# Two-layer attention and feed-forward kernel: first-layer transfers spread over the turns, and half of the last feed-forward begun inside the attention

## The edit

In the first layer, each row's key parts are written to DRAM once per part (6 transfers a row instead of 12), and three transfers per half tile, not one, build each key tile from them. The large weights are loaded in 10 transfers, two per turn from turn 0, where 4 transfers stood ahead of the turns. The zero fills go two per turn over 8 turns, each over a slice of every expert's places, where they went four per turn over 4 turns; a row's scatter waits only for the slices up to its own. Rows are chosen and scattered in other batches and turns. The fills of the key and value tiles with ones move from GpSimd, ahead of the value copies, to VectorE, inside the expert loop.

In the second attention, `LEAD` is 7 in place of 5 and some side pieces move to other steps. After the last maxima, 20 steps of the last two turns take rows 0 to 3 of the feed-forward in five pieces each: statistics, normalisation, turning, first product and its eviction (by VectorE, two banks), and breakpoint with place. Two rows' Gelus and row 0's interpolation stand in the turn that finishes the last row. The feed-forward has four sets of tiles, laid over tiles that are free by then, and its loop does the rest: interpolation and second product of all rows, and the first half of rows 4 to 7. On VectorE `below_and_place`, `between` and `row_out` hold, unchanged, the passes that stood in the old loop (breakpoint and place, interpolation, output).

```diff
     PARTS = [(0, 2), (1, 1), (2, 0), (0, 1), (1, 0), (0, 0)]
+    RUNS = [(0, 3, 0), (3, 2, 1), (5, 1, 2)]
     SETS = 4
...
     assert UNITS == STEPS
-    LEAD = 5
-    OT_AT, ONT_AT, WO_AT, MT_AT = (1, 2), 4, 5, 12
+    LEAD = 7
+    OT_AT, ONT_AT, WO_AT, MT_AT = (1, 3), 5, 7, 11
...
-        return (1, 3, 5) if t < -1 else (7, 10, 14)
-    BATCHES = [(0, 2), (2, 4), (4, 6), (6, 7), (7, 8)]
+        return (1, 3, 5) if t < -1 else (5, 9, 13)
+    BATCHES = [(0, 2), (2, 4), (4, 5), (5, 6), (6, 7), (7, 8)]
     CHOSEN_AT = {last + 3: k for k, (_, last) in enumerate(BATCHES[:-1])}
-    SENT_AT = {5: [0], 6: [1], 7: [2], 8: [3], 9: [4], 10: [5, 6]}
+    SENT_FIRST = {6: 0, 7: 1, 8: 3}
+    SENT_LAST = {7: 2, 8: 4, 9: 5, 10: 6}
     UB, YB, PB = 4, 4, 3
...
+        def in_parts(ap):
+            return [ap[:, a * FC * S:(a + 1) * FC * S].rearrange("p (j s) -> p j s", j=FC) for a in range(4)]
+        def one_part(ap):
+            return ap.rearrange("p (j s) -> p j s", j=FC)
         ff = [[t0, hm, t2, yl, yr],
...
+              in_parts(v_all[:].rearrange("p r k d -> p (r k d)"))
+              + [one_part(qsts[0][:].rearrange("p g s -> p (g s)").bitcast(F32))],
+              in_parts(ew1[:].rearrange("p e h -> p (e h)"))
+              + [one_part(qsts[1][:].rearrange("p g s -> p (g s)").bitcast(F32))],
+              in_parts(ew2[:].rearrange("p e j c -> p (e j c)"))
+              + [one_part(w1_pair[:].rearrange("p a h -> p (a h)"))]]
+        ufs = [y[:, 0] for y in yin]
+        ufTs = [y[:, 1].rearrange("p i d -> p (i d)") for y in yin]
...
+        AHEAD, PIECES = 4, 5
+        def ahead(t, m):
+            q = (t - (B - 2)) * STEPS + m - (STEPS - LEAD)
+            return divmod(q, PIECES) if 0 <= q < AHEAD * PIECES else (None, None)
+        fh_early = ring("hidden2_early", [banks(0), banks(1)], [(r, o) for r in range(AHEAD) for o in range(2)])
+        fh = ring("hidden2", [banks(0, 2), banks(3, 2)], list(range(AHEAD, B)))
+        ufTr = ring("turned2", [banks(2)], list(range(B)))
         for_out = ring("out2", [banks(5), banks(6)], list(range(B)))
...
             sp.dma_start(b2_pad[0:1, :], f_b2.rearrange("(a d) -> a d", a=1)).then_inc(biases_in, 16)
-            for dst, src in ((ew1[:], e_w1.rearrange("e c h -> c e h")),
-                             (ew2[:], e_w2.rearrange("e (j p) c -> p e j c", p=P)), (fw1[:], f_w1),
-                             (fw2[:], f_w2.rearrange("(j p) c -> p j c", p=P))):
-                sp.dma_start(dst, src).then_inc(late_in, 16)
+            late = [(ew1[:, e:e + 2], e_w1[e:e + 2].rearrange("e c h -> c e h")) for e in range(0, E, 2)]
+            late += [(ew2[:, e:e + 2], e_w2[e:e + 2].rearrange("e (j p) c -> p e j c", p=P)) for e in range(0, E, 2)]
+            late += [(fw1[:], f_w1), (fw2[:], f_w2.rearrange("(j p) c -> p j c", p=P))]
             def clear(z):
...
                     sp.wait_ge(zeros_set, 1)
-                rows = E * ROOM // ZCHUNKS
-                sp.dma_start(xs[z * rows:(z + 1) * rows].rearrange("(p r) d -> p (r d)", p=P), zeros)\
-                  .then_inc(xs_cleared, 16)
+                sp.dma_start(xs.rearrange("(e z p r) d -> z e p (r d)", e=E, z=ZCHUNKS, p=P // E)[z], zeros)\
+                  .then_inc(xs_cleared[z // 2], 16)
             def key_stack(b, o):
-                sp.dma_start(ksts[b % SETS][64 * o:64 * o + MASKROW].rearrange("p g k -> p (g k)"), kd[b, o])\
-                  .then_inc(kst_in[b % SETS].sem, 16)
+                for r, n, slot in RUNS:
+                    row = 64 * o + DK * r
+                    sp.dma_start(ksts[b % SETS][row:row + DK * n].rearrange("p g k -> p (g k)"),
+                                 kd[b, o, DK * slot:DK * (slot + n)]).then_inc(kst_in[b % SETS].sem, 16)
...
                     load_ctx(t + 1)
-                if t < ZTURNS:
-                    for z in range(t * ZCHUNKS // ZTURNS, (t + 1) * ZCHUNKS // ZTURNS):
+                if r0 is not None:
+                    sp.wait_ge(*k_low.upto(r0))
+                    for slot in range(3):
+                        for o in range(2):
+                            sp.dma_start(kd[r0, o, DK * slot:DK * (slot + 1)].rearrange("d (g k) -> (d g) k", k=K),
+                                         kparts[r0 % 2][64 * o:64 * (o + 1), slot])\
+                              .then_inc(kd_written[r0 % 2].sem, 16)
+                    for dst, src in late[2 * t:2 * (t + 1)]:
+                        sp.dma_start(dst, src).then_inc(late_in, 16)
+                if 1 <= t <= B:
+                    for z in range(2 * (t - 1), 2 * t):
                         clear(z)
-                if t == 6:
-                    sp.wait_ge(xs_cleared, 16 * ZCHUNKS)
-                    for qst in qsts:
+                if t == B + 1:
+                    for qst in qsts[1:]:
                         for o in range(2):
                             mask_row(qst, o, onerow, S)
-                if r0 is not None:
-                    sp.wait_ge(*k_low.upto(r0))
-                    for r, (_, kp) in enumerate(PARTS):
-                        for o in range(2):
-                            sp.dma_start(kd[r0, o, DK * r:DK * (r + 1)].rearrange("d (g k) -> (d g) k", k=K),
-                                         kparts[r0 % 2][64 * o:64 * (o + 1), 2 - kp])\
-                              .then_inc(kd_written[r0 % 2].sem, 16)
...
                     key_stack(b, o)
+                if n == 28:
+                    for r in range(B):
+                        sp.wait_ge(xs_cleared[r], 16 * 2)
+                    for o in range(2):
+                        mask_row(qsts[0], o, onerow, S)
                 if n == 29:
...
                 r0, _, _, r3 = stages0(t)
+                if t in SENT_FIRST:
+                    send(SENT_FIRST[t], (0,))
                 if r3 is not None:
                     power("x1", r3).then_inc(rstd_ready["x1"].sem, 1)
+                if t in SENT_FIRST:
+                    send(SENT_FIRST[t], (1,))
                 if r0 is not None:
...
                         base(r0 + 1)
-                for r in SENT_AT.get(t, []):
-                    if r == 0:
-                        pool.wait_ge(xs_cleared, 16 * ZCHUNKS)
-                    send(r)
+                if t in SENT_LAST:
+                    send(SENT_LAST[t])
             send(B - 1)
...
             pool.wait_ge(*routed.upto(2 * NT - 1))
-            for kst in ksts:
-                pool.memset(kst[:], 1.0).then_inc(stacks_set, 1)
-            for v in vsts:
-                pool.memset(v[:], 1.0).then_inc(stacks_set, 1)
...
                 b, f, c = stages1(t)
+                if c is not None and c >= 2:
+                    add_experts(c)
+                    layer_input(c)
                 if 1 <= t < B - 1:
...
                 if c is not None and c >= 2:
-                    add_experts(c)
-                    layer_input(c)
                     if c + 2 < B:
...
                     query_parts(c)
-            for t in TURNS2:
-                a = stages2(t)[0]
-                if a is not None:
-                    power("x3", a).then_inc(rstd_ready["x3"].sem, 1)
+            for r in range(B):
+                power("x3", r).then_inc(rstd_ready["x3"].sem, 1)
...
                 copy(oraw[:, g], ov.slot((b, g))).then_inc(ov.free((b, g)), 1)
+            def gelus(r):
+                _, left, _, yl, yr = ff[r % 4]
+                a.wait_ge(*left_ready.upto(r))
+                if r >= 4:
+                    a.wait_ge(*for_out.filled(r - 4))
+                a.activation(yl[:], left[:], ACT.Gelu, bias=below[:, 0:1])
+                a.activation(yr[:], left[:], ACT.Gelu, bias=above[:, 0:1]).then_inc(gelu_ready.sem, 1)
...
                             raw_out(f, GROUPS - 1)
-                        if m == ONT_AT:
+                        if t == B and m in (OT_AT[0], WO_AT):
+                            gelus((OT_AT[0], WO_AT).index(m))
+                        if m == ONT_AT + 1:
                             a.wait_ge(*misc.filled(("onT", f)))
...
                             .then_inc(misc.free(("mT", t + 1)), 1)
-                    if c is not None and m == query_steps(t)[1]:
+                    if c is not None and m == query_steps(t)[1] + 1:
                         a.wait_ge(*misc.filled(("vT", c)))
                         copy(vT[:], misc.slot(("vT", c))[:, 0:S]).then_inc(misc.free(("vT", c)), 1)
...
+            for r in range(B):
+                n, g = r + AHEAD, r + 2
+                if n < B:
+                    a.wait_ge(*ufTr.filled(n))
+                    copy(ufTs[n % 2][:], ufTr.slot(n)[:, 0:S]).then_inc(ufTr.free(n), 1)
+                    a.wait_ge(*fh.filled(n))
+                    a.wait_ge(*place_ready.upto(n - AHEAD))
                     for j in range(FC):
-                        last = a.activation(ff[r % 2][0][:, j], fh.slot(r)[:, j * S:(j + 1) * S], ACT.Identity,
```

(185 more changed lines are left out.)

44 lines of the change are left out of this document (2 added, 42 removed).

## What the kernel has to compute

```python
x = x + _L0_xattn_ref(_layernorm(x), ctx, q_w, k_w, norm_w, gate_w, gate_b)   # one head, causal over x, all of ctx, gated
x = x + _L0_ffn_ref(_layernorm(x), router_w, w1, w2)                          # 8 experts, top 2, hidden 512, exact gelu
x = x + _L1_xattn_ref(_layernorm(x), ctx, ctx, w_q, w_k, w_v, w_o, mask)      # 16 heads of 8 channels
x = x + _L1_ffn_ref(_layernorm(x), w1, b1, w2, b2)

def _L1_ffn_ref(x, w1, b1, w2, b2):
    h = float2fix(x @ w1 + b1, 8)          # rounded to multiples of 1/256
    h = pwlin_gelu_basic(h, 8, 8)          # straight lines between 33 breakpoints of gelu on [-4, 4]
    h = float2fix(h, 8)
    return float2fix(h @ w2 + b2, 8)
```

## Baseline

| | |
|---|---|
| median of 3 runs | 612.71 us (612.08 to 613.64) |
| the profiled execution: its time, its span | 614.3 us, 611.8 us |
| TensorE matmul busy | 448.3 us (73%) |
| VectorE busy | 406.2 us (66%) |
| ScalarE busy | 289.5 us (47%) |
| GpSimd busy | 194.9 us (32%) |
| chain that ended last, by engine | PE 35%, DVE 29%, SPq 12%, POOL 8%, issue 7%, ACT 5% |
| mean granted TensorE clock | 0.866 |

### Its profile

The page is one execution under the profiler, slowest core; times in us unless marked ns, Lnnn a source line. Parts: engine busy times, 40 slices in busy tenths (PEclk is TensorE's granted clock), DMA queues, the critical chain, the costliest instruction groups (busy, mean ns, idle before and its releaser), DMA issues.

```text
span 611.8 us, 10917 instructions
## 1 busy us (share of the span) xinstructions
PE 448.3 (73%) x3546; PEld 281.6 (46%) x3546; DVE 406.2 (66%) x984; ACT 289.5 (47%) x554; POOL 194.9 (32%) x321
## 2 busy tenths in 40 slices
PE   3966989871291999904989989889898885565554
PEld 2654766661191899901123333333343332454444
DVE  3744777855239263215988899998999502498993
ACT  1433444420260456600037777777777883452530
POOL 6423337447339000045473444624200000001100
PEclk9978999986596899965558999999999897788976
DMA  6976653401220278112111122303210000000000
GB/s 200 350 227 225 222 136 88 111 24 43 70 68 23 66 138 175 52 50 59 36 29 27 33 54 48 79 20 80 50 33 3 3 3 1 0 9 19 17 9 17
DMA packets 44581, 44.36 MB, mean 73 GB/s; under 512 B 5855, under 2 KB 38254, under 8 KB 43758
## 3 DMA queue, kind: packets, MB, share of 16 engines
q1 hardware_dynamic: 42118, 39.28, 24.4%
q0 software_dynamic: 2048, 4.20, 2.4%
q10 hardware_dynamic: 360, 0.16, 0.1%
HBM read 19.80 MB, written 20.38 MB: 66 GB/s over the span
## 4 chain that ended last, share of the span: by engine, by line
PE 35%; DVE 29%; SPq 12%; POOL 8%; issue 7%; ACT 5%; DMA 2%; POOLq 0%; ACTq 0%; DVEq 0%
DVE mx L1124 12%; PE ps L1404 6%; SPq L501 6%; PE ps L1417 5%; PE ps L1516 5%; PE ps L1457 4%; POOL routed_dram L603 4%; ACT pT L815 3%; DVE wa L1102 2%; PE ps L1441 2%; SPq L466 2%; PE ps L1552 2%; SPq L472 2%; POOL rstd_x L588 2%; PE ps L1561 2%
## 5 line engine op out<-in xcount | busy, mean ns | idle before, releaser
L1124 DVE TENSOR_REDUCE mx<-ps 128x1 f32<-128x512 f32 x256 | 160.4, 684 | 15.4 <-PE ps L1441 13.2
L815 ACT ACTIVATE pT<-ps 128x512 f32<-128x512 f32 x256 | 139.1, 597 | 28.4 <-PE ps L1457 24.5
L1516 PE MATMUL ps<-pT,vst 128*32 128x256 f32 x1024 | 85.0, 405 | 2.5 <-ACT oraw L730 0.7
L1441 PE MATMUL ps<-kst,qst 49*128 49x512 bf16 x256 | 69.3, 424 | 5.3 <-DVE mx L1124 4.0
L587 POOL TENSOR_TENSOR veps_x<-mv_x,eps 128x2 f32<-128x2 f32 x32 | 6.2, 195 | 193.3 <-DVE mv_x L902 193.2
L1457 PE MATMUL ps<-qst,kst 52*128 52x256 bf16 x512 | 52.3, 280 | 10.0 <-ACT pT L815 9.3
L1404 PE MATMUL ps<-uTs,w1s 128*128 128x128 f32 x312 | 44.3, 288 | 15.6 <-DVE uTs L1111 15.6
L659 POOL DMA_INDIRECT yin<-expert_out_dram,comb_i x32 | 31.3, 978 | 74.3 <-issue 74.3
L1457 PEld LDWEIGHTS ps<-qst,kst 52*128 52x128 bf16 x512 | 16.9, 94 | 68.3 <-issue 64.8
L1404 PEld LDWEIGHTS ps<-uTs,w1s 128*128 128x128 f32 x312 | 40.4, 202 | 17.3 <-DVE uTs L1111 16.7
L800 ACT ACTIVATE hm<-ps 128x512 f32<-128x512 f32 x39 | 23.3, 597 | 51.5 <-PE ps L1404 51.5
(11 more groups left out here) (261 smaller groups left out, 857.1 us busy)
## 6 DMA issues: line engine op xcount, KB each, us to landing
routed_dram<-qst SPq DMA_DIRECT2D x16, 512.0 KB, 5.5
k_stack_dram<-kparts SPq DMA_DIRECT2D x96, 64.0 KB
kst<-k_stack_dram SPq DMA_DIRECT2D x16, 384.0 KB, 4.8
qst<-qparts SPq DMA_DIRECT2D x91, 32.0 KB
oraw<-routed_dram SPq DMA_DIRECT2D x39, 64.0 KB, 2.1
expert_out_dram<-oraw SPq DMA_DIRECT2D x39, 64.0 KB, 1.9
ctxn<-in_ctx_dram SPq DMA_DIRECT2D x8, 256.0 KB, 3.2
ew<-in_L_ffn_w_dram SPq DMA_DIRECT2D x1, 2048.0 KB, 10.0
```

Source lines behind the costliest of these rows:

```text
L815: a.activation(pT1[:, (t * STEPS + m) % PB, o].rearrange("p j s -> p (j s)"), sT.slot((t, m, o)), ACT.Exp, scale=scale1).then_inc(sT.free( ...
L1124: last = v.tensor_reduce(mx1[:, i, o, g:g + 1], s1.slot((r, n, o)), AX_X, ALU.max)
L1441: mm(s, qst[own, g, i * P:(i + 1) * P], kst[own, g], start=not masked, stop=True)\
L1516: last = mm(ov.slot((b, g))[32 * j:32 * j + 32], vsts[b % 2][:, k, 4 * g + j, :], pT1[:, (b * STEPS + m) % PB, j % 2, j // 2, :], start=(k ...
```

## Expected

It took SyncE's queue to pace the opening, GpSimd's fills to stall the expert loop, VectorE to bound the feed-forward, TensorE and ScalarE the attention's last turns: -10 - 1 - 12 - 25 + 11 = -37, about 576 us, between 562 and 592.

## Timing with the edit

Faster: a run takes 3.4% less time than it did.

The changed kernel took 593.82 us (591.22 to 594.82), against 613.17 us (612.08 to 614.96) for the kernel before it in the same comparison: a ratio of 0.9659, interval 0.9621 to 0.9698. It is faster by 3.4%, about half of what was forecast (37 us).

A forecast was written before the change was run, and what follows sets the result against it.

The forecast's parts named there:

- -11 (first layer): First layer: 10 us saved in the opening turns by a lighter SyncE queue, about 1 us in the closing sends.
- -12 (expert loop): Expert loop: VectorE's 14.77 us routing-weight operation shrinks to well under 1 us, fills give back perhaps 2; 12 us saved.
- -25 (feed-forward): Last feed-forward: rows 0 to 3 taken to their breakpoints earlier and a filled pipeline; 25 us less.
- +11 (paid in the attention): Attention's last turns: twenty steps stretch by 8 us, last turn's Gelus and passes 2, longer prologue lead 1.
- 14.77 us stall of a small VectorE operation: Expert loop: routing-weight operation lasts while GpSimd fills the stacks; shrinks to well under 1 us with fills on VectorE.
- the fills cost 2 us on VectorE: Expert loop: six fills, spread over blocks on VectorE, give back perhaps 2 us.
- The credit of 10 us for a lighter queue: First layer's opening turns: roughly 29 us leave SyncE's queue, only 10 us credited because full turns also keep TensorE busy.
- that the closing turns would follow: First layer's end: closing sends stay bound by VectorE's routing steps and GpSimd, about 1 us less; opening's 10 us kept.
- 8 us for twenty stretched steps: Attention's last turns: about 10 us of added matmuls, transposes and in-order waits stretch twenty steps by 8 us.
- 20 of it for the passes taken out: Last feed-forward: taking rows 0 to 3 to their breakpoints earlier removes about 4 x 5 us.
- 5 for the filled pipeline: Last feed-forward: the pipeline, already filled when the loop starts, saves some 5 us.

## Review

### Why the forecast had the direction right and the size wrong

**What made the kernel faster.** All of it comes from the second attention and the last feed-forward: with that part of the change alone the kernel took 590.25 us where the kernel before took 612.32 (ratio 0.9643), the whole change's gain (0.9659) within the intervals. It has two sources. The moved steps and the longer lead alone took the kernel to 604.75 us, a ratio of 0.981, about 9 to 12 us: a turn of the attention went from 25.1 to 23.7 us, since TensorE no longer waits at mid-turn for a row's normalisation. The rest, from 604.75 to 590.25 us, is the feed-forward rows taken early: the last feed-forward fell from 96.1 to 60.0 us, and 20.3 + 2.9 us of that were paid in the attention's last turns.

**Where the forecast failed.** It put -37 us together from -11 (first layer), -12 (expert loop), -25 (feed-forward) and +11 (paid in the attention). Read from the ends of the stages in the two traces, the first layer gave -2.65 and the expert loop +5.95: +3.3 together where -23 was forecast, and this is the half that failed. The last two terms came to -36.1 and +24.0 (0.8 + 20.3 + 2.9). Their sum, -12.1 where -14 was forecast, is near by luck: an error of 11 us in the one cancels an error of 13 in the other. And the moved steps of the attention, for which the sum has no gain, brought -11.5 us between the first exponential and the last maxima (168.8 to 157.3 us), which hid nearly half of what the first two terms missed.

- *The fills.* The forecast took the 14.77 us stall of a small VectorE operation, which lasted until GpSimd's six fills had ended, and let the fills cost 2 us on VectorE, so that 12 us were to be saved. The stall did go (14.84 us to 0.17). But the fills cost VectorE 3.47 us for a key tile and 1.76 for a value tile, as on GpSimd (3.46 and 1.77), 17.4 us in all. VectorE makes the copy between two products in each block, and a block lasts only 1.9 us, so little of them is hidden: most of the time came back under another name. At the 29th of the loop's 39 blocks, past all fills, the changed loop is 2.0 us ahead of the old one (71.8 us from the loop's first Gelu, one per block, against 73.8), not 12. With the key tiles filled as half as many 32-bit words the expert loop shortened by 7.8 us and the kernel took 585.56 us. Of that, 6.8 us are the fills' own time; TensorE's mean granted clock from 176 to 200 us was 1.00 in that run and 0.79 in the changed kernel. The fill's price stood in the trace of before, in GpSimd's rows. The Trainium skill, "VectorE: DVE Perf Modes", section "Zero memsets can be issued as uint32 (trn2)", says that a memset takes one cycle per element whatever the type; 3.47 us for 4096 bfloat16 and 1.76 us for 2048 float32 elements agree with one price for every element, and so does the halved fill, here with a value other than zero.
- *The key loads.* The diff makes three transfers of what was one for each half key tile, in a loop whose blocks are loaded and stored through the same queue. The forecast has no term for it. From 236 us on TensorE waited 5.3 us for block loads, where the kernel before has no such wait in its late blocks, and the last ten blocks took 26.9 us against 19.0: a loss of 7.9 us, which turns the 2.0 gained into the +5.95 of the loop. With one load a half tile again, and twice the key writes, the last ten blocks took 21.3 us (what holds the other 2.3 was not followed up) and the loop fell from 99.3 to 93.5 us between its first and last Gelu.
- *The first layer.* The credit of 10 us for a lighter queue was nearly right at the point where it was looked at: the last row's key part came at 103.31 us, not 111.72. The step that failed is the next, that the closing turns would follow. There a row's four scatters (4.8 us) stand ahead of the next row's normalisation in GpSimd's program. Some did so before, but rows 4 and 5, which were chosen together, now wait for their places one by one: GpSimd stops for a row's places five times, not three. Of 8.4 us, 5.8 were lost before the first expert product. With the normalisation ahead of the scatters that product came at 155.91 us, not 161.98, and the kernel took 585.32 us. Across kernels that keep the old first layer it comes at 162.5 to 164.6 us, and in the run with halved fills, whose first layer is the changed one, at 164.09, so the 161.98 us of the changed kernel is hardly a gain at all.
- *What the spreading did.* With the old key transfers put back into the changed kernel the first expert product came at 178.14 us and the kernel took 606.56 us. So it was the halved key writes, about 16 us, that helped; the rest of the first-layer part cost about 13 us (178.14 against 164.63). Part of that is the order on GpSimd, about 6 us by the run with the normalisation ahead. Another part shows in the loads: in the stretch 20 to 120 us the median landing of a context load rose from 3.2 to 9.9 us, with zero fills now issued ahead of it in the queue in eight turns where they had stood in the first four. That the fills cause it was not tried.
- *The early rows.* The price in the attention's last turns was taken from sums of busy time (8 us for twenty stretched steps), and the stretch from the last maxima to the last exponential grew by 20.3 us, to 45.7; with the moved steps but no early rows it took 25.9. The chain there shows one row after another, each piece waiting for the one before. One row, from statistics to place, in the chain of the changed kernel:

```profile
476.65 0.40 DVE stats_x L924 x2
...
477.68 0.72 POOL rstd_x L611
...
478.42 0.61 DVE yin L934 x2
...
479.17 0.41 PE ps L1502 x2
...
481.45 2.02 PE ps L1507 x4
...
483.50 0.88 DVE t L1223 x2
...
486.82 1.23 DVE t L1178
...
488.04 0.40 DVE stats_x L924 x2
```

  The next row's statistics start 11.4 us after this row's, and the four rows make up the 45.7 us between the last maxima and the last exponential, while VectorE is busy for little more than half of that time (25.9 us from 476 to 523). So the term was mis-sized because it added up work where the chain of each row ruled. TensorE's clock differs too: the four rows took 11.4, 12.6, 10.0 and 11.1 us at mean granted clocks of 0.85, 0.73, 1.00 and 0.85. What remains open is how much two overlapping rows would save, as TensorE is busy for 38.3 of the 47 us from 476 to 523; no run tried it.
- *The feed-forward.* -25 was forecast, 20 of it for the passes taken out and 5 for the filled pipeline; -36.1 was measured. The filling was the term that was mis-sized. Before, 17.1 us passed from the last residual add (515.74) to the first interpolation pass (532.86). After, row 0's passes are done by then, and row 1's begin 3.6 us behind it (535.10 against 531.52). That is 13.5 us and not 5; the other 22.6 are near the 20 put on the passes.

### What to carry to other kernels

Work that moves to another engine keeps its price until a row shows another: look up its rows on the old engine, and ask whether the new one stands on the path in that stage. Follow a saving to the end of its stage, through every engine whose order the diff changes; here 8.4 us at the last key part became 2.65 at the first expert product. Where pieces of a new pipeline follow each other on alternating engines, add up one item's chain and not the engines' busy times.

### What was not expected of the hardware

- A fill costs by the element, not by the byte, and the same on both engines: 128x4096 bfloat16 takes 3.47 us on VectorE and 3.46 on GpSimd, 128x2048 float32 1.76 and 1.77. Written as 32-bit words, a key tile took 1.76.
- A VectorE `tensor_scalar` of 128x16 elements lasted from 183.69 us for 14.84 us, until GpSimd's row of six fills, back to back, had ended at 198.50. It did not slip in between two fills. The Trainium skill, "SBUF — State Buffer", section "Who interferes with whom", says that such an operation in a two-port mode and a GpSimd instruction block each other for a whole instruction; the trace agrees that it blocks, and shows it to last over several instructions that follow without a gap.
- Most key writes hold SyncE's queue for 0.60 us each, but the first three of a turn can hold it longer: 1.17, 1.31 and 1.00 us in the first such turn of the kernel before (twelve took 9.31 us), and 1.36, 1.43 and 1.74 us in a turn of the run with the old key transfers put back (twelve took 10.37 us, from 43.02 us on). What makes them longer is not shown.
